# Cross-attention and routed head experts: turned tiles of x from a second layout, and the last batch's first output projection held back

### What is the reference?

```python
def xattn(x, ctx, mask):
    q = layernorm(x)
    scores = where(mask, -1e9, einsum('bqd,bkd->bqk', q, ctx) / sqrt(512))
    atted = swapaxes(softmax(scores) @ ctx, -1, -2)
    return einsum('bdl,ol->bdo', atted, W_merge) + b_merge

def ffn(h):
    rw = gating(h)                       # (b, t, 16)
    q, k, v = [einsum('bte,bted->btd', rw, einsum('btc,ecd->bted', h, w)) for w in (q_proj, k_proj, v_proj)]
    attn = softmax(where(causal, q @ k.T / 8, -inf)) @ v
    mixed = attn[:, :, None, :] * rw[..., None]
    return einsum('bted,edc->btc', mixed, o_proj)

x = x + xattn(x, ctx, mask)              # x2
out = x + ffn(layernorm(x))
```

### What was edited?

Every turned tile of x now comes by DMA: the kernel has a further input `x_t`, which holds each tile of x already turned. ScalarE and VectorE make the halves of `hT` from the loaded tile `XT` instead of from psT; the low half overlays `XT`. The normalised rows are still turned by TensorE. The rows of x are still loaded too, for the moments.

For the last batch alone the slots of the attention's steps change. Half 0's output projection stood at slots 28 to 31; it now stands at 31 to 37, partly in halves (even tile, odd tile), between the scores, turned probabilities and values of half 1. Those move forward, and to the banks psQ0 and psQ1; half 1's projection uses psQ2 and psQ3. The gates of half 1 are loaded in four pieces (`last_in`) as the parts of `spread` come free.

```diff
 LATE_QK = 2
 QK_T_AT = ({15: 0, 18: 1, 31: 2, 34: 3},
-           {15: 0, 18: 1, 31: 2, 34: 3})
+           {15: 0, 18: 1, 26: 2, 32: 3})
 SCORES_AT = ({18: 0, 20: 1, 34: 2, 36: 3},
-             {18: 0, 20: 1, 34: 2, 36: 3})
+             {18: 0, 20: 1, 28: 2, 33: 3})
 INVERT_AT = ({19: 0, 21: 1, 35: 2, 37: 3},
-            {19: 0, 21: 1, 35: 2, 37: 3})
-PROBS_T_AT = ({21: 0, 23: 1, 37: 2, 39: 3},) * 2
-SCALE_AT = ({20: 0, 22: 1, 36: 2, 38: 3},) * 2
+            {19: 0, 21: 1, 29: 2, 34: 3})
+PROBS_T_AT = ({21: 0, 23: 1, 37: 2, 39: 3},
+              {21: 0, 23: 1, 30: 2, 34: 3})
+SCALE_AT = ({20: 0, 22: 1, 36: 2, 38: 3}, {20: 0, 22: 1, 30: 2, 34: 3})
 GATES_T_AT = {11: 0, 29: 1}
 SPREAD_SLOT = 16
 SPREAD_1_SLOT = 3
-VALUES_AT = ({25: 0, 41: 1},) * 2
+LAST_SPREAD_AT = {31: (0, 1), 34: (2,), 36: (3,)}
+VALUES_AT = ({25: 0, 41: 1}, {25: 0, 35: 1})
 MIX_AT = ({26: (0, 0), 27: (0, 1), 28: (0, 2), 29: (0, 3),
            42: (1, 0), 43: (1, 1), 44: (1, 2), 45: (1, 3)},
-          {26: (0, 0), 27: (0, 1), 28: (0, 2), 29: (0, 3),
-           42: (1, 0), 43: (1, 1), 44: (1, 2), 45: (1, 3)})
+          {26: (0, 0), 27: (0, 1), 32: (0, 2), 34: (0, 3),
+            36: (1, 0), 37: (1, 1), 38: (1, 2), 39: (1, 3)})
 MIX_LO_AT = tuple({k + 1: job for k, job in at.items()} for at in MIX_AT)
-PROJECT_AT = tuple({k + 2: job + ((0, 1),) for k, job in at.items()} for at in MIX_AT)
+PROJECT_AT = ({k + 2: job + ((0, 1),) for k, job in MIX_AT[0].items()},
+              {31: (0, 0, (0,)), 32: (0, 0, (1,)), 33: (0, 1, (0, 1)), 34: (0, 2, (0,)), 35: (0, 2, (1,)),
+                36: (0, 3, (0,)), 37: (0, 3, (1,)), 38: (1, 0, (0, 1)), 39: (1, 1, (0, 1)), 40: (1, 2, (0, 1)),
+                41: (1, 3, (0, 1))})
+STORE_Y_AT = ({31: 0, 33: 1, 47: 2, 48: 3}, {38: 0, 39: 1, 47: 2, 48: 3})
 Y_AT = ({31: 0, 32: 1, 47: 2, 48: 3},
-        {31: 0, 32: 1, 47: 2, 48: 3})
+        {38: 0, 39: 1, 41: 2, 42: 3})
 GATES_1_SLOT, GATES_3_SLOT = 0, 1
 ADD_AT = {0: (), 1: (0, 1), 2: (2,), 3: (3,), 4: (4,), 5: (5,), 6: (6,), 7: (7,)}
 
 
 SUM_SLOT, NORM_SLOT, H_T_SLOT = 2, 4, 6
-X1_T_SLOT, X1_MOMENTS_SLOT, X1_SCORE_SLOT, X1_INV_SLOT, X1_LOW_SLOT = 0, 3, 4, 5, 6
+X1_HIGH_SLOT, X1_MOMENTS_SLOT, X1_SCORE_SLOT, X1_INV_SLOT, X1_LOW_SLOT = 2, 3, 4, 5, 6
...
+            XT = [raw(f"XT{p}", [P, D]) for p in range(2)]
...
+        hT_lo_over = [sb(f"hT{p}_lo", [P, D], F32R) for p in range(2)]
...
+        def score_bank(i, ab):
+
+            return psQ[0] if i == 3 and last_batch(ab) else psM
+
+        def value_bank(h, ab):
+
+            return psQ[1] if h == 1 and last_batch(ab) else psM
+
+        def project_banks(h, ab):
+
+            return (psQ[2], psQ[3]) if h == 1 and last_batch(ab) else (psO, psM)
+
...
+        def turned(t):
+
+            return x_t.rearrange("(t p) d -> t p d", p=P)[bass.ds(t, 1)].rearrange("a p d -> p (a d)")
...
+                    sp.dma_start(xt_first[n], turned(n)).then_inc(ld_xt[n], 16)
                     sp.dma_start(x_first[n], row(x, n)).then_inc(ld_x[n], 16)
...
+                def load_xt(t, p):
+
+                    if isinstance(t, int) and t == 0:
+                        sp.wait_ge(x1_max_ready, TILES)
+                    else:
+                        sp.wait_ge(qkv_summed, PAIRS * t)
+                    sp.dma_start(XT[p][:], turned(t + X1_LEAD)).then_inc(xt_in, 16)
...
+                def load_last_spread(u):
+
+                    sp.wait_ge(mix_lo, 8 * (B - 1) + u + 1)
+                    sp.wait_ge(st_gates, 32 * B)
+                    for part in range(2):
+                        first_row = 4 * u + part
+                        gate = gates_dram[B - 1, 1, first_row:first_row + 3:2, :].partition_broadcast(DH)
+                        sp.dma_start(spread[part * DH:(part + 1) * DH, 2 * u:2 * u + 2, :], gate).then_inc(last_in[u], 16)
...
+                        if cross and g == 0 and not (is_first(b) and j == 0):
+                            load_xt(t, (j + 1) % 2)
...
-                        if lead and k == SPREAD_1_SLOT:
+                        if lead and qkv and k == SPREAD_1_SLOT:
                             load_spread(b - 1, 1)
-                        if lead and k == 1:
-                            store_y(b - 1, 1)
-                        if lead and k == 5:
+                        if attn and last_batch(ab):
+                            for u in LAST_SPREAD_AT.get(k if qkv else SLOTS + k, ()):
+                                load_last_spread(u)
+                        if attn and job(STORE_Y_AT, k, b) is not None:
+                            store_y(ab, job(STORE_Y_AT, k, b))
+                        if lead and k == (5 if qkv else 8):
                             load_resid(b - 1, 2)
                             load_resid(b - 1, 3)
-                        if lead and k in (16, 17):
-                            store_y(b - 1, k - 14)
                         if qkv and k == 21:
                             load_resid(b, 0)
                             load_resid(b, 1)
-                        if qkv and k == 31:
-                            store_y(b, 0)
...
+                def turned_high(t1, p):
+
+                    if isinstance(t1, int) and t1 < X1_LEAD:
+                        act.wait_ge(ld_xt[t1], 16)
+                        src = xt_first[t1]
+                    else:
+                        act.wait_ge(xt_in, 16 * (t1 - X1_LEAD + 1))
+                        src = XT[p][:]
+                    act.activation(hT[p][0][:], src, ACT.Copy).then_inc(xt_hi, 1)
...
-                        if cross and g == X1_T_SLOT:
-                            copy_rows(p1)
+                        if cross and g == X1_HIGH_SLOT:
+                            turned_high(t1, p1)
...
+                def turned_low(t1, p):
+
+                    dve.wait_ge(xt_hi, t1 + 1)
+                    src = xt_first[t1] if isinstance(t1, int) and t1 < X1_LEAD else XT[p][:]
+                    dve.tensor_tensor(hT[p][1][:], src, hT[p][0][:].bitcast(F32), ALU.subtract).then_inc(xt_lo, 1)
...
-                            dve.wait_ge(spread_in, 32 * (2 * ab + h + 1))
+                            if h == 1 and last_batch(ab):
+                                dve.wait_ge(last_in[u], 32)
+                            else:
+                                dve.wait_ge(spread_in, 32 * (2 * ab + h + 1))
...
-                def x1_score(p, rows_moved):
-
-                    bank = next_bank(moved_lo, rows_moved, has_high=False)
+                def x1_score(t1, p):
+
+                    bank = next_bank(xt_lo, t1 + 1, has_high=False)
...
-                        if cross and g == X1_T_SLOT:
-                            move_rows(H, x1_in, 32 * (t + 1))
-                            x1_moved = moves.now()
                         if prepare and g == SUM_SLOT:
                             sum_x2(t + 1, b + (j + 1) // TILES)
                         if cross and g == X1_SCORE_SLOT:
-                            x1_score((j + 1) % 2, x1_moved)
+                            x1_score(t + X1_LEAD, (j + 1) % 2)
...
-                            if i % 2 == 1:
+                            if last_batch(ab) and i == 2:
+                                pe.wait_ge(attT_out, 2 * ab + 1)
+                            elif last_batch(ab) and i == 3:
+                                pass
+                            elif i % 2 == 1:
...
-                            if u == 0:
+                            if u == 0 and parts[0] == 0:
                                 pe.wait_ge(wo_lo, OC)
                                 pe.wait_ge(attT_out, h2 + 1)
                                 if h == 0:
                                     pe.wait_ge(G_lo, min(ab + 2, B) if isinstance(ab, int) else ab + 2)
-                                else:
+                                elif not last_batch(ab):
                                     pe.wait_ge(y_ready, 2 * h2 - 1)
+                                if h == 0 and last_batch(ab):
+                                    pe.wait_ge(exp_done, TILES * ab + 3)
                             pe.wait_ge(mix_lo, 4 * h2 + u + 1)
                             for i in parts:
                                 for c in range(2):
                                     for n, (a, w) in enumerate(products(mixedT, Wo)):
-                                        last = pe.matmul((psO, psM)[i][:], a[:, 2 * (u % 2) + c, place(i)],
+                                        last = pe.matmul(project_banks(h, ab)[i][:], a[:, 2 * (u % 2) + c, place(i)],
                                                          w[:, 2 * u + c, :], start=(u == 0 and c == 0 and n == 0),
                                                          stop=(u == 3 and c == 1 and n == 2))
                                 if u == 3 and i == 0:
                                     last.then_inc(even_projected, 1)
-                            last.then_inc(mix_used, 1)
+                            if parts[-1] == 1:
```

(66 more changed lines are left out.)

### What does the profiler show before the change?

The page is one execution under the profiler, slowest core; times in us unless marked ns, Lnnn a source line. Parts: engine busy times, 40 slices in busy tenths (PEclk is TensorE's granted clock), DMA queues, the critical chain, the costliest instruction groups (busy, mean ns, idle before and its releaser), DMA issues.

```text
span 929.8 us, 16166 instructions
## 1 busy us (share of the span) xinstructions
PE 894.8 (96%) x5000; PEld 834.4 (90%) x5000; DVE 646.0 (69%) x1964; ACT 224.3 (24%) x570; POOL 126.0 (14%) x333
## 2 busy tenths in 40 slices
PE   6679999999999999999999999999999999999976
PEld 5579999999999899999999999999999999999965
DVE  6788877767586776767777676776758676666643
ACT  4522312213131221212212131211312121121121
POOL 3221111201111110111111011110101211110100
PEclk9699999999999999999999999999999999999997
DMA  8912513144141531334113441414314251132131
GB/s 265 342 54 77 171 38 83 60 113 134 49 116 38 135 104 48 104 86 152 47 60 93 94 153 37 113 40 119 129 45 107 64 145 38 50 91 69 35 72 42
DMA packets 63493, 88.60 MB, mean 95 GB/s; under 512 B 10297, under 2 KB 33497, under 8 KB 63170
## 3 DMA queue, kind: packets, MB, share of 16 engines
q1 hardware_dynamic: 63426, 87.84, 32.3%
HBM read 68.68 MB, written 19.14 MB: 94 GB/s over the span
## 4 chain that ended last, share of the span: by engine, by line
PE 79%; DVE 7%; issue 6%; DMA 4%; SPq 1%; DVEq 1%; ACT 1%; POOLq 1%; POOL 1%; ACTq 0%
PE psQ L1212 47%; PE psO L1305 10%; PE psM L1305 9%; PE psT L1130 3%; DMA MASK<-in_mask 2%; PE psT L1162 2%; PE psO L1153 2%; PE psM L1280 2%; DMA merge_lo<-merge_scratch 1%; PE psT L1145 1%; DVE neg_mx L1043 1%; PE psT L1147 1%; DVE acc L919 1%; PE psT L1239 1%; PE psT L1220 1%
## 5 line engine op out<-in xcount | busy, mean ns | idle before, releaser
L1212 PE MATMUL psQ<-Wqkv_hi,hT_hi 128*128 128x384 f32 (+1 forms) x1024 | 352.6, 344 | 4.7 <-DVE hT_lo L795 2.9
L1212 PE MATMUL psQ<-Wqkv_lo,hT_hi 128*128 128x384 f32 (+1 forms) x1024 | 347.6, 339 | 0.0
L1212 PE MATMUL psQ<-Wqkv_hi,hT_lo 128*128 128x384 f32 (+1 forms) x1024 | 347.6, 339 | 0.0
L919 DVE SCALAR_TENSOR_TENSOR acc<-psQ,RW,acc 128x192 f32<-128x192 f32 x448 | 165.0, 411 | 130.9 <-PE psQ L1212 128.6
L1212 PEld LDWEIGHTS psQ<-Wqkv_hi,hT_hi 128*128 128x128 f32 x1024 | 193.3, 189 | 11.1 <-DVE hT_lo L795 3.3
L1212 PEld LDWEIGHTS psQ<-Wqkv_lo,hT_hi 128*128 128x128 f32 x1024 | 193.4, 189 | 4.7
L1212 PEld LDWEIGHTS psQ<-Wqkv_hi,hT_lo 128*128 128x128 f32 x1024 | 193.4, 189 | 0.0
L551 POOL TENSOR_TENSOR pow_tmp<-b_mv,eps 128x1 f32<-128x1 f32 x32 | 7.5, 234 | 682.0 <-DVE b_mv L872 682.0
L755 ACT ACTIVATE mixedT_hi<-spread 128x512 fp32r<-128x512 f32 x64 | 40.5, 632 | 203.6 <-DVE spread L1095 148.2
L619 ACT ACTIVATE hT_hi<-psT 128x512 fp32r<-128x512 f32 x64 | 38.0, 595 | 134.5 <-PE psT L1130 134.5
L1305 PE MATMUL psO<-Wo_hi,mixedT_hi 128*128 128x512 f32 x128 | 55.1, 431 | 2.7 <-DVE mixedT_lo L1086 2.7
(11 more groups left out here) (178 smaller groups left out, 1283.5 us busy)
## 6 DMA issues: line engine op xcount, KB each, us to landing
spread<-gates_scratch SPq DMA_DIRECT2D x32, 512.0 KB, 6.6
X<-in_x SPq DMA_DIRECT2D x32, 256.0 KB, 2.7
x_scratch<-X SPq DMA_DIRECT2D x32, 256.0 KB, 2.0
resid<-x_scratch SPq DMA_DIRECT2D x32, 256.0 KB, 4.1
out<-resid SPq DMA_DIRECT2D x32, 256.0 KB, 2.4
merge_hi<-merge_scratch SPq DMA_DIRECT2D x28, 256.0 KB, 2.9
merge_lo<-merge_scratch SPq DMA_DIRECT2D x28, 256.0 KB, 3.3
H<-in_x SPq DMA_DIRECT2D x27, 256.0 KB, 2.9
```

The costliest lines, as they stand in the source:

```text
L919: dve.scalar_tensor_tensor(out=acc[e][:], in0=src, scalar=w, in1=acc[e][:], op0=ALU.mult, op1=ALU.add).then_inc(expert_added, 1)
L1212: last = pe.matmul(psQ[g % 4][:, 0:first_col(g) + PW], a[:, c * P:(c + 1) * P], w[:, c, E + g * PW - first_col(g):E + (g + 1) * PW], start ...
```

### How fast was the old version?

| | before |
|---|---|
| median of 3 runs | 931.87 us (930.38 to 932.78) |
| profiled execution, its own time | 931.5 us |
| its span in the profile | 929.8 us |
| mean granted TensorE clock | 0.982 |
| TensorE matmul busy (PE) | 894.8 us, 96% |
| VectorE busy (DVE) | 646.0 us, 69% |
| ScalarE busy (ACT) | 224.3 us, 24% |
| TensorE in the chain that ended last | 79% |
| L1130 `psT<-ident,H`, 128x128 turnings | x236, 36.1 us busy |
| `X<-in_x`, `H<-in_x` loads | 256.0 KB each, 2.7 and 2.9 us to landing |

### Did it help?

The kernel now needs 2.3% less time.

| | before | after |
|---|---|---|
| median | 931.12 us (4 runs) | 910.31 us (4 runs, 908.96 to 910.61) |
| ratio, 95% interval | | 0.9773 (0.9753 to 0.9792) |
| profiled execution, its own time | 931.5 us | 910.46 us |
| span | 929.8 us | 908.7 us |
| mean granted TensorE clock | 0.982 | 0.989 |

The account below looks back on a forecast made before the run. TensorE, matmul-busy 96% of the span from about 80 to 898 us, was taken as the bound. 931.9 - 12.4 (turnings) - 8 (tail) = 911.5 us, with 0 for the start; range 906 to 917 us.

Parts of the forecast that it names:

- TensorE bounds the full part, and four turnings cost 0.46 us: Full part, about 80 to 898 us: TensorE sets the time; 0.46 us saved per tile, 12.4 us over 27 tiles.
- The loads that replace them bring no new wait: Full part: 256 KB a tile lands in 2.9 us, DMA engines under half busy, scores four slots later; no new wait.
- The start counts 0: Start: five more x_t loads where DMA is nearly full, against a shorter chain for the first tiles; 0 us.
- The tail: 8 of 11 us come back: Behind the last expert matmul: 8.1 us idle and some 3 us of low clock filled by projection; 8 us gained.
- The sum behind the 11 us: Tail, two stretches of 10 us: 8.1 us idle plus some 3 us lost to the lower level of the clock.
- The 3 us taken back for VectorE's passes: Tail: VectorE still has all its passes in a shorter stretch, so only 8 of the 11 us were counted.
- The other side: a late XT stalls every tile by 0.8 us: Full part: late XT stalls ScalarE, VectorE, then scores, some 22 us over 27 tiles, about 934 us; chance of slower 0.02.

### Why was the prediction right in its sum and wrong in its two sizes?

The kernel became 20.8 us faster, from 931.1 to 910.3 us, 1.2 us from the forecast of 911.5 us. The main cause is the new order of the last batch: with it alone the kernel took 917.0 us, 14.1 us less, and with the turned tiles alone 921.2 us, 9.9 us less. The forecast had it the other way round, 12.4 us for the turnings and 8 us for the tail. One size was too large and the other too small, and that the errors nearly cancelled was luck.

- *TensorE bounds the full part, and four turnings cost 0.46 us.* This held. Tiles 3, 7, 11, 15, 19 and 23, which have no merge tile to wait for, each became 0.45 to 0.47 us shorter (31.53 to 31.07 us, for one). A single turning lasts 272 ns in the trace, but four of them moved the next expert matmuls by only 0.46 us, since they overlap; 27 x 4 x 272 ns would have been 29 us. The Trainium skill, "TensorE: Matmul & The Clock Gate", "Part 4: PE-mode transpose", gives about 275 ns for a 128x128 transpose in the context of one kernel, measured in bf16; by that figure alone the term would be an estimated 30 us. The trace agrees with the figure as a duration, here in fp32, and shows that it isn't the cost in a stream.
- *The loads that replace them bring no new wait.* This step failed. From tile 1 to tile 27 the change saved 8.4 us where 26 x 0.46 = 12.0 us were counted, and TensorE's waits for the merge tiles (parts of the first stage's output matrix, 256 KB each, used in the third tile of each batch but the last) grew from 1.7 us in 3 waits to 4.7 us in 9. The DMA engines were read as under half busy. Already before, three of the page's 40 slices between 80 and 898 us are at half or over, and from 196 to 206 us, where a batch's first merge loads stand, the share was 0.51; with the change it was 0.87, and a merge tile took 3.9 us to landing instead of 3.3. With the turned tiles alone the same stretch saved 11.0 us, with 2.5 us of such waits. So the loss comes mostly of the two halves together. The change also moved the store of y of tile 2, in every batch, ahead of the loads of spread and XT in the same queue; it waits for its rows until 196.15 us in the batch shown, and XT and spread follow at 196.54 and 197.07 us, some 5 us before the merge loads (201.78 us). With the stores of tiles 2 and 3 put back behind these loads XT went out at 193.44 us, the merge waits fell to 3.6 us and the stretch by 2.0 us. The time went to 909.1 us, which isn't clear of the 910.3 us, and another execution of the same full part (the kernel after with matmuls left out in its last batch alone) took 2.0 us longer in the stretch. So it is shown that the store's wait holds the loads back; what it costs in time stays open. With the load of XT moved behind those of spread the merge waits were 8.6 us and the kernel took 914.3 us: how close XT stands to the merge loads matters as well.
- *The start counts 0.* The first expert matmul came 1.9 us earlier (37.88 us against 39.78), but tile 1 began 0.6 us later. VectorE is busy for 9.61 us from 50 to 60 us, with the low halves of the weights among its work, in both kernels; the normalised rows came 3.5 us late for TensorE instead of 2.9, and from 64 to 70 us the granted clock was 0.72 instead of 1.00. That the change did this isn't shown: with useless matmuls put only into the tail of the kernel before, one execution reached tile 1 at 68.8 us, 1.0 us later than another of the same start. The step was off by less than that, 0.6 us.
- *The tail: 8 of 11 us come back.* Too small; 13.1 us came back, from tile 31 to the end, with the turned tiles and without them. The sum behind the 11 us had looked at two windows only, with 8.1 us idle; TensorE's waits from the last expert matmul on were 0.7 + 1.5 + 2.3 + 1.5 + 2.7 = 8.7 us, and the clock was worth 3.6 us: with 28 useless matmuls put into these waits the kernel took 926.9 us instead of 931.2, the tail 57.2 us instead of 60.8, and the clock stayed at 1.00 from 900 to 920 us. 8.7 + 3.6 = 12.3 of the 13.1 us; the other 0.8 us no run accounts for. So of the 5.1 us that were missing, 3 are the deduction and some 1.2 the waits and the clock counted too low. The 3 us taken back for VectorE's passes had no row behind them: in the kernel after, VectorE is busy 5.70 us from 880 to 890 us and 6.43 us from 890 to 900 us, and TensorE waits for it nowhere in these 20 us.
- *Why the order of the last batch gives so much.* What ends the kernel is a chain of latencies, from the last q and k over scores, softmax, turned probabilities and values to the first mix, in which TensorE has little to do. Before the change it ran after 11 us of projection (48 matmuls at 0.23 us) whose result none of its steps needs; only a bank of the projection was waited for, for 0.7 us. With 40 of those 48 matmuls left out of the kernel after, 9.2 us of work, it was not faster but slower (914.8 us, with 2.2 us of the loss in the tail by the profile): the waits of 2.4 us for the scaled probabilities and 1.5 us for the first mix opened again, and the clock fell to 0.54 in one window. The Trainium skill, "TensorE: Matmul & The Clock Gate", section "HAM oscillation — how this bites in real kernels", advises, for matmuls that wait for loads between short bursts, to restructure the loop so that TensorE stays warm. This tail agrees: the low clock cost it 3.6 us.
- *The other side: a late XT stalls every tile by 0.8 us.* It didn't happen. XT landed 3.0 us after its issue in the median (2.5 to 4.0), and no wait for it reached TensorE in the tiles from 84 us on.

### What carries over to other kernels?

At the end of a kernel look for the latency chain and for matmul work that nothing waits for, and move that work into the chain's waits: here it cost nothing there and kept the clock up. Count the waits and the low clock over the whole tail, from the last full stretch to the end, and deduct only what a row supports. When a load is added to a queue, list what stands ahead of and behind it with their waits; a store that moved by one slot in the same queue was seen to delay two loads by about 3 us. Read the DMA engines' share where the new load meets the others, not over the whole run: here it went from 0.51 to 0.87 in such a place.

### What did the runs show of the hardware?

- 28 more matmuls in the waits of the tail made the kernel 4.3 us faster (931.2 to 926.9 us): from 900 to 920 us the granted clock rose from 0.69 and 0.63 to 1.00, the level of 2.4 GHz; at 914 to 917 us of the kernel before, 512-column matmuls had followed each other at 0.43 us, at 1.2 GHz, and from 918 us on at 0.23 us.
- After a wait of 3.5 us for the normalised rows of the first tiles the granted clock from 64 to 70 us was 0.72 in the kernel after, but 1.00 in the kernel with the turned tiles alone, which had the same wait: the length of one wait didn't settle it.
- With a 256 KB load issued 1.8 us later, behind two loads of 512 KB instead of ahead of them, the waits for a third kind of load were 8.6 us in all instead of 4.7 (one execution each; the medians were 914.3 and 910.3 us).
